# The tap sums of the queries' and keys' depthwise convolution on VectorE accumulate in PSUM, half an image at a time

**Profile.** How to read it: one execution, slowest core, us unless ns; L and a number is a source line. 1 busy time by engine, 2 the same in 40 slices (tenths; PEclk the granted TensorE clock), 3 DMA queues, 4 the chain that set the end, 5 groups by cost and what they waited for, 6 DMA issues and landing times.

```text
span 10285.2 us, 176575 instructions
## 1 busy us (share of the span) xinstructions
PE 7907.0 (77%) x54832; PEld 2574.0 (25%) x54832; DVE 7526.2 (73%) x6480; ACT 6467.1 (63%) x11834; POOL 6297.6 (61%) x4443
## 2 busy tenths in 40 slices
PE   5576668887788877888788886888878874888658
PEld 2122222222222222222222222222222221222212
DVE  1688758886788867887588867888578876889630
ACT  2343348774577746776477755777467763877468
POOL 0577637774587746776377745777368773777320
PEclk7565579988898988888798988889889885999789
DMA  2556525654356525665156543555255551565200
GB/s 62 161 178 197 179 68 186 192 181 122 126 187 188 185 71 181 190 187 176 63 186 189 187 127 122 182 187 186 77 169 188 181 182 51 187 192 178 86 26 20
DMA packets 768722, 1537.26 MB, mean 149 GB/s; under 512 B 85528, under 2 KB 412996, under 8 KB 758800
## 3 DMA queue, kind: packets, MB, share of 16 engines
q1 hardware_dynamic: 767760, 1525.52, 47.5%
HBM read 1272.74 MB, written 252.44 MB: 148 GB/s over the span
## 4 chain that ended last, share of the span: by engine, by line
PE 37%; issue 18%; DVE 14%; DMA 11%; ACT 10%; POOL 5%; SPq 4%; ACTq 0%; DVEq 0%; POOLq 0%
PE ps L1842 7%; PE ps L1774 6%; DMA job_u<-u_scratch 6%; PE ps L1762 5%; PE ps L1710 4%; ACT probs_buf L1226 4%; DVE rings L1440 4%; DVE ps L1419 3%; DVE job_buf L1440 3%; PE ps L1749 2%; POOL hc_buf L993 2%; PE ps L1942 1%; PE ps L1943 1%; PE ps L1791 1%; ACT rings L1213 1%
## 5 line engine op out<-in xcount | busy, mean ns | idle before, releaser
L1226 ACT ACTIVATE probs_buf<-ps 128x384 f32<-128x384 f32 x6912 | 3146.4, 491 | 1197.9 <-PE ps L1842 1131.1
L993 POOL TENSOR_TENSOR hc_buf<-rings,rep 128x768 f32<-128x768 f32 x1152 | 2091.4, 1815 | 1207.1 <-DVE rings L1440 793.6
L1842 PE MATMUL ps<-qp_buf,kp_buf 108*128 108x384 bf16 x6912 | 2289.8, 352 | 605.0 <-ACT probs_buf L1226 274.4
L993 POOL TENSOR_TENSOR hc_buf<-job_buf,rep 128x768 f32<-128x768 f32 x1152 | 2092.0, 1816 | 994.2 <-DVE job_buf L1440 989.0
L1419 DVE TENSOR_TENSOR ps<-ps,rep 128x768 f32<-128x768 f32 x2304 | 2177.3, 945 | 525.4 <-PE ps L1750 420.2
L1774 PE MATMUL ps<-probs_buf,v_buf 128*13 128x384 f32 x13824 | 1584.7, 533 | 77.7 <-DVE att_buf L1458 46.6
L1762 PE MATMUL ps<-hc_buf,sum_states 128*32 128x144 f32 x24576 | 1508.1, 333 | 144.0 <-POOL hc_buf L993 110.3
L1749 PE MATMUL ps<-st_buf,pick_channel 96*128 96x512 bf16 x2304 | 1011.3, 439 | 601.4 <-DVE rings L1440 232.4
L1440 DVE TENSOR_TENSOR_SCAN job_buf<-rings,ps 128x768 f32<-128x768 f32 x768 | 1368.7, 1782 | 101.1 <-ACT rings L1213 54.8
L1842 PEld LDWEIGHTS ps<-qp_buf,kp_buf 108*128 108x128 bf16 x6912 | 649.7, 98 | 3090.4 <-ACT probs_buf L1226 2132.9
L1213 ACT ACTIVATE st_buf<-st_buf,a_cols 128x768 f32<-128x768 f32 x1152 | 1062.0, 927 | 92.1 <-DMA st_buf<-delta_scratch 91.5
(11 more groups left out here) (190 smaller groups left out, 8297.3 us busy)
## 6 DMA issues: line engine op xcount, KB each, us to landing
st_buf<-delta_scratch SPq DMA_DIRECT2D x1152, 384.0 KB
rings<-delta_scratch SPq DMA_DIRECT2D x1152, 384.0 KB
part_scratch<-job_buf SPq DMA_DIRECT2D x1152, 72.0 KB, 3.3
st_buf<-part_scratch SPq DMA_DIRECT2D x192, 432.0 KB, 7.0
rep<-xd_scratch SPq DMA_DIRECT2D x192, 384.0 KB
job_u<-u_scratch SPq DMA_DIRECT2D x192, 192.0 KB
delta_scratch<-job_buf SPq DMA_DIRECT2D x192, 192.0 KB, 4.8
qp_buf<-qk_scratch SPq DMA_DIRECT2D x864, 36.0 KB
```

The source lines that it names most:

```text
L993: pool.tensor_tensor(hc[tile % 2][:, chunk(kk, v)], h_ring[t % 2], rep_third(1, kk, v), ALU.mult).then_inc(s["hc_ready"], 1)
L1226: act.activation(probs[(m % 2) * HG + h], bank(slots["score", p]), ACT.Exp, scale=SCALE)\
L1842: pe.matmul(bank(slots["score", p]), k_parts[:, h, m * 128:(m + 1) * 128], q_ring[:, (kk * NS + q) % 2, h, :], start=True, stop=True).then ...
```

**Starting point.**

- median of 3 runs: 10277.98 us (10254.69 to 10307.78)
- the profiled execution's own time: 10287.01 us
- its span: 10285.2 us
- mean granted TensorE clock: 0.825
- busy: PE, DVE, ACT, POOL: 7907.0, 7526.2, 6467.1, 6297.6 us
- chain that ended last: PE 37%, issue 18%, DVE 14%, DMA 11%, ACT 10%, POOL 5%

**Reference program.**

```python
x = x + _L0_conv_ref(_gn(x), ...)
x = x + _L1_conv_ref(_gn(x), ...)      # x: (8, 96, 48, 48) float32
...
def _L0_conv_ref(x, ...):
    xz = jnp.einsum('bchw,oc->bohw', x, in_proj_w)
    xx, z = jnp.split(xz, 2, axis=1)
    xx = conv_general_dilated(xx, conv_w, ..., feature_group_count=D_EXP) + conv_b   # 3x3
    xx = jax.nn.gelu(xx, approximate=False)
    ...                                  # four scan directions
    x_dbl = jnp.einsum('bkdl,kcd->bkcl', xs, x_proj_w)
    ...
def _L1_conv_ref(x, w_qkv, w_dw, w_proj):
    qkv = jnp.einsum('oc,bchw->bohw', w_qkv, x)
    qkv = conv_general_dilated(qkv, w_dw, ..., feature_group_count=3 * C)            # 3x3, depthwise
    q, k, v = jnp.split(qkv, 3, axis=1)
    ...
    q = q / jnp.maximum(jnp.linalg.norm(q, axis=-1, keepdims=True), EPS)
    k = k / jnp.maximum(jnp.linalg.norm(k, axis=-1, keepdims=True), EPS)
    attn = jax.nn.softmax(jnp.einsum('bhnd,bhmd->bhnm', q, k) * SCALE, axis=-1)
```

**Change tried.** Each of q and k is convolved in two halves of 24 rows. The nine taps of a half run one after another, each waiting for the one before; taps 0 to 7 write their sum to PSUM banks 5, 6 and 7 (8 rows of the image in each), and tap 8 reads it there and writes the finished half to SBUF. There are 36 operations of 1,152 columns instead of 18 of 2,304. As banks 5 to 7 are VectorE's then, the projection of a front's chunk goes to bank 4 instead of bank 6, with two new waits on TensorE: before the layer norm's matmuls, for the copy of the front's second projection, and before the second norm's, for that of the sixth.

```diff
--- before.py
+++ after.py
@@ -45,7 +45,7 @@
 PAD2 = (H // 2 + 2) * PADW
 RD, LEAD = 6, 5
 LN_EXP_TABLES = "natural_log_exp_and_others"
-DVE_CHAIN = 35
+DVE_CHAIN = 53
 
 
 
@@ -414,7 +414,7 @@
 
         def front_bank(fb):
 
-            return 1 if isinstance(fb, int) and fb == 1 else BANK_Y
+            return 1 if isinstance(fb, int) and fb == 1 else 4
 
         loads = [(in_proj, "in_projT"), (conv_w[0], "conv_w_a"), (conv_w[1], "conv_w_b"),
                  (conv_bias[0], "conv_b_a"), (conv_bias[1], "conv_b_b"), (x_proj[0], "x_proj_a"),
@@ -1394,21 +1394,23 @@
 
             def conv(chain, work, done):
 
-                marks = {}
-                for tap in range(9):
-                    for j, (dst, pad, w) in enumerate(work):
-                        if tap == 0:
-                            ins = dve.tensor_scalar(square(dst), window(pad, 0), w[:, 0:1], None, ALU.mult)
-                        else:
-                            chain.wait(marks[j])
-                            ins = dve.scalar_tensor_tensor(out=square(dst), in0=window(pad, tap),
-                                                           scalar=w[:, tap:tap + 1], in1=square(dst),
-                                                           op0=ALU.mult, op1=ALU.add)
-                        if tap == 8 and j == len(work) - 1:
-                            ins.then_inc(s[done], 1)
-                        else:
-                            marks[j] = chain.mark(ins)
-                chain.wait()
+                acc = ps[0:C, 5:8, 0:PC].rearrange("p a (h w) -> p a h w", w=W)
+                for j, (dst, pad, w) in enumerate(work):
+                    for hf in range(2):
+                        half_rows = slice(hf * (H // 2), (hf + 1) * (H // 2))
+                        for tap in range(9):
+                            src = window(pad, tap)[:, half_rows, :].rearrange("p (a h) w -> p a h w", a=3)
+                            to = acc if tap < 8 else \
+                                square(dst)[:, half_rows, :].rearrange("p (a h) w -> p a h w", a=3)
+                            if tap == 0:
+                                ins = dve.tensor_scalar(to, src, w[:, 0:1], None, ALU.mult)
+                            else:
+                                ins = dve.scalar_tensor_tensor(out=to, in0=src, scalar=w[:, tap:tap + 1], in1=acc,
+                                                               op0=ALU.mult, op1=ALU.add)
+                            if (j, hf, tap) == (len(work) - 1, 1, 8):
+                                ins.then_inc(s[done], 1)
+                            else:
+                                chain.link(ins)
 
             def mult_b(kidx, kk, q, t, first):
 
@@ -1717,8 +1719,8 @@
                     pe.wait_ge(s["f_std"], (fb + 1) * 2)
                 else:
                     pe.wait_ge(s["f_xd"], fb * 12 + c)
-                pe.matmul(bank(BANK_Y), x_proj[0][:, 0:128], uc[0][:, :], start=True, stop=False)
-                pe.matmul(bank(BANK_Y), x_proj[1][0:64, 0:128], uc[1][:, :], start=False, stop=True)\
+                pe.matmul(bank(front_bank(fb)), x_proj[0][:, 0:128], uc[0][:, :], start=True, stop=False)
+                pe.matmul(bank(front_bank(fb)), x_proj[1][0:64, 0:128], uc[1][:, :], start=False, stop=True)\
                   .then_inc(s["f_xp"], 1)
 
             def first_chunks(fb, chunks):
@@ -1934,6 +1936,7 @@
                 if fb is not None:
                     first_chunks(fb, 2)
                     pe.wait_ge(s["f_pad"], 2 * (fb * CHUNKS + 3))
+                    pe.wait_ge(s["f_xd"], fb * 12 + 2)
                 pe.wait_ge(s["y_summed"], b + 1)
 
                 def over_channels(dst, w, x, c):
@@ -1992,6 +1995,8 @@
                         front_chunk(fb, c)
                 for n in range(NORMS):
                     pe.wait_ge(s["n_sq"], b * NORMS + n + 1)
+                    if fb is not None and n == 1:
+                        pe.wait_ge(s["f_xd"], fb * 12 + 6)
                     if n >= 2:
                         pe.wait_ge(s["n_max"], b * NORMS + n - 1)
                     for i in range(3):
```

**Forecast.** VectorE's taps were taken to bound the stage in two images, the front's TensorE and ScalarE chain in six. Savings of 52 + 18 = 70 us from 10,278 gave 10,208 us, range 10,165 to 10,250.

**Outcome.** New time over old: 0.9972, so close to no change.

| | before | after |
|---|---|---|
| median | 10275.89 us (20 runs, 10251.68 to 10307.78) | 10243.72 us (20 runs, 10212.89 to 10301.61) |
| ratio to before | | 0.9972, 95% interval 0.996 to 0.9984 |
| span of the profiled execution | 10285.2 us | 10229.5 us |
| mean granted TensorE clock of it | 0.825 | 0.823 |
| busy VectorE, GpSimd | 7526.2, 6297.6 us | 7332.8, 6079.6 us |

The kernel is 32 us faster by the medians, where 70 us was forecast. The two profiled executions differ by more than that, 56 us, since single executions of one kernel spread by tens of microseconds.

A forecast was written before the change was run, and what follows sets the result against it.

The forecast's parts named there:

- VectorE and GpSimd take turns while both work in SBUF, and tap sums in PSUM end that: Stage behind the second block's qkv projection: half-image taps at most 1.42 us, GpSimd adds 2.58 us each once sums are in PSUM.
- The prediction's rival: PSUM taps still take turns with GpSimd's adds: 92 us per image instead of 78.5, about 10,430 us; slower given 0.06.
- 52 us in the two images without a front: Taps' chain there takes about 52 us instead of 78.5, VectorE still ending last: 26 us saved in each image.
- 3.5 us in each of six images with a front: Front's TensorE and ScalarE chain stays; only GpSimd's backlog at its end goes, about 3.5 us an image.
- The new wait costs 0.5 us an image, 3 us in all: TensorE's wait for the copy of the front's second projection may cost 0.5 us an image, leaving 6 x 3 = 18 us.
- The sum and the range: 52 + 18 = 70 us saved, giving 10,208 us, range 10,165 to 10,250; faster by over 0.5% given 0.75.

**Why the gain came as forecast in its direction, but at less than half its size.**

The main cause of the measured outcome: the taps' stage gave about 70 us, and one new wait of TensorE took about half of it back. The wait stands ahead of the layer norm, for ScalarE's copy of the front's second projection. Added alone to the kernel before, it made that kernel slower (10311.95 against 10274.72 us, ratio 1.0036, interval 1.0018 to 1.0054). With this wait moved behind the layer norm's matmuls and all else of the change kept, the kernel took 10198.50 against 10274.72 us, ratio 0.9936 (0.9917 to 0.9954), where the change as made has 0.9972 (0.996 to 0.9984; 10243.72 against 10275.89 us).

- **VectorE and GpSimd take turns while both work in SBUF, and tap sums in PSUM end that: right.** GpSimd's sixteen adds went from 77.3 to 41.4 us and VectorE's tap from 4.96 us for 2,304 columns to 1.41 us for 1,152. The Trainium skill, "GPSIMD Engine Reference", section "Specifications", says that GpSimd shares its SBUF interfaces with VectorE and that instructions of VectorE with two SBUF inputs contend. The traces agree: beside taps with two SBUF inputs an add took 4.87 us in the mean, beside taps with their sum in PSUM 2.6 us. The prediction's rival, that they would go on taking turns and the time would rise to 10,430 us, did not happen.
- **52 us in the two images without a front: right.** The stage went from 78.6 to 52.4 us in both. With the tap sums in PSUM in these two images alone the kernel took 10226.56 us against 10269.87, ratio 0.9945, interval 0.9926 to 0.9965, which is 36 to 76 us.
- **3.5 us in each of six images with a front: right within a microsecond.** The stage went from 79.6 to 79.9 us before to 75.4 to 77.9 us after, 17.0 us in all where 21 was forecast (20.3 us in the traces of two of the other kernels, PSUM taps in these six images alone and the wait moved). ScalarE and TensorE still work through the front for as long as before (ScalarE's wait for TensorE stayed 7.62 us), and only GpSimd's backlog went.
- **The new wait costs 0.5 us an image, 3 us in all: this step failed.** The pause itself was sized well: TensorE stands 0.94 to 0.99 us ahead of the layer norm instead of 0.57. What follows it was missed, and the wait measured 37 us (18 to 55 by its interval) instead of 3. In the five traces with this wait in its place the granted clock fell to its low level (0.50) 1.5 to 1.9 us behind the start of the layer norm in none to two of the six images, 7 of 30 together. It stayed there 85.3 us with TensorE over 90% busy. In the three traces without it (the kernel before, tap sums in PSUM in the last two images alone, the wait moved) the clock did so in none of 18. Each fall lengthened the layer norm's stage from about 120 to 138 us (from 117 to 133 us in a first image).
- **How much of the 37 us the falls are.** By these counts they would cost 7 / 30 x 6 x 17 = 24 us, and the pauses 0.4 us x 6 = 2 us. The executions that were not traced have their mean granted clock on record: it was 0.822 over the 12 executions with the wait alone against 0.826 over the 17 of the kernel before beside them, and 0.828 over the 6 with the wait moved. A fall puts about 40 us more at half of the full clock (85.3 us instead of mostly 41 to 51), which is 0.5 x 40 / 10,275 = 0.002 of the mean, so 0.004 less stands for about two falls an execution, 34 us (an estimate). That fits the 37 us, but it is not shown that the falls are all of it.
- **The sum and the range.** With 69.5 us saved and 37 us lost the sum is 32 us, as measured. The 10,243.72 us lie within the range of 10,165 to 10,250, near its end. That is luck: the range had no term for such a loss. The kernel with the wait moved, at 10,198.50 us, came out near the predicted 10,208 us.

Three other explanations fell. One was that saved time is lost again through the clock wherever it is saved: the last two images kept theirs. Another was that the earlier end of the taps shifts the clock behind it. But the bank and the waits without any change of the taps already cost 0.19% (0.03 to 0.35%). The changed kernel with its taps' stage held at the old length (79.84 us) by repeated taps was 0.52% slower than before, and the kernel with the wait moved has the earlier end and no such loss. The third was that bank 4 costs: with bank 4 in use and only the wait moved, nothing was lost that can be seen.

That the place of this wait costs the time is shown by adding it and by moving it. That it does so through the clock rests on the falls: 7 in 30 images with it and none in 18 without would come by chance in about 3 cases of 100, if the images are taken as independent. How a pause 0.4 us longer brings a fall is open. The traces show one condition more: in all seven falls TensorE's clock had risen to its full level 15.2 to 15.6 us ahead of the layer norm. It had done so in only 4 of the other 23 images with the wait; in 5 of the 18 without it, it had too, and none fell.

**What to carry to other kernels.**

A new wait of TensorE is priced not only by its length but by where it stands: look for what the granted clock does in the microseconds behind it, over several images or executions, since one trace can show none of it. (The kernel with the tap sums in PSUM in the six images with a front has the wait, and its trace shows no fall.) Put a wait that guards a bank where the bank is next written, not at the head of the stage; here moving that one line was worth about 37 us by the two ratios (0.9936 and 0.9972), more than the whole measured gain of 32 us. When VectorE and GpSimd run side by side and hold each other up (taps of 4.96 us beside adds of 4.87 us), give VectorE's sum a place in PSUM: here GpSimd's adds then took 2.6 us and VectorE's half-image taps 1.41 us.

**What the runs showed of the hardware.**

The granted TensorE clock fell while TensorE was busy, not while it was idle: in the fourth image of the kernel with the wait alone it was 0.50 for 84.5 us, in which TensorE was busy for 77.00 us. It also fell for 41.0 us in the fifth image of the kernel before, with TensorE busy for 34.27 us of them. When it fell went with the pause just ahead: behind 0.57 us the full level lasted 21.7 us or more into the layer norm in all 18 images, behind 0.94 to 0.99 us it ended 1.5 to 1.9 us into it in 7 of 30. The Trainium skill, "TensorE: Matmul & The Clock Gate", section "What's actually happening", describes the low level as the idle and default one, which activity releases; here the measurement decides, and long stretches at the low level came in the middle of work.
